# Causal attention in pairs of heads, with its fp32 products in four partition quarters

## The chip, the cores and the metric

The kernel runs on one core of a Trainium2 chip. The metric is the device time of one execution in microseconds (us).

## The reference, cut to what matters

The program is eight layers over x of 4 x 512 x 512: four pairs of an attention-like layer and a feed-forward layer, each added to x through a tanh gate. The change touches only the attention of the last pair: 16 heads of width 32, causal, with the context both as keys and as values and no projections.

```python
def _mha(q, k, v):          # q = layernorm(x), k = v = ctx_2048, 4 x 512 x 512 each
    scores = einsum('bhqd,bhkd->bhqk', qh, kh) / sqrt(32)
    scores = where(ki <= qi, scores, -10000.0)
    attn = softmax(scores, axis=-1)
    return einsum('bhqk,bhkd->bhqd', attn, vh)
x = x + tanh(g_xattn[3]) * _mha(layernorm(x), ctx_2048, ctx_2048)
```

## The kernel before, in words

All layers run one after the other on the one core, each in a stage with its own semaphores and a barrier at its end. The stage of the change is `attention_causal` (L2068), called by `layer3_xattn` (L2612) after the normalised x and the context have been turned and split into two fp16 parts (qT and kT, each 128 partitions x 2 parts x 4 chunks x 2048 tokens). What follows it, `int8_linear` and its preparation, waits for the barrier.

The work is cut into 64 items, an item being one head and one of the four sequences b of 512 tokens. The heads' rows are stacked by DMA: for each head, six DMAs on SP's queue (L2118, L2119) bring 32 partitions x 2048 tokens each into three 32-row groups of qs and ks, so that one product with 96 rows gives q times k in nearly full precision. Four head slots are there, and SP runs ahead: heads 0 to 2 before anything else, head + 3 while head is worked on. SP also carries the row shifts: two DMAs of 1 KB per item (L2132) that put the negated row maxima as two fp16 rows under the stack in qs. SP issues in the order of its program, so what stands behind a wait or behind other DMAs goes later.

For one item the engines do this:

- TensorE, `score_for_top` (L2175): four causal strips of scores, queries on the partitions, of 128 to 512 columns with a masking product of 128 columns each (L2180, L2182). It is done four items ahead.
- VectorE, `tops` (L2317): the maximum of each strip (L2325), then the shift as a high and a low fp16 number (L2329, L2331).
- TensorE, `turn_shift` (L2191) turns the shifts; ScalarE copies them (L2271); SP moves them into qs (L2132).
- TensorE, `score` (L2194): the scores again with keys on the partitions and the shift included (L2200, L2201), one item ahead. ScalarE takes the exponential in three pieces (L2279).
- TensorE, `mix` (L2205): exponentials in fp32 times 64 columns, 32 of values and 32 of ones, in four products of 512, 384, 256 and 128 columns (L2210). Rows 0 to 31 of the bank are the numerator, rows 32 to 63 the sums.
- VectorE copies the sums to a 32-partition quarter (L2336), ScalarE the numerator (L2287), and only then may the next mix write the same PSUM bank.
- VectorE takes the reciprocal of one 128-column quarter per item (L2339). Once per head GpSimd multiplies (L2160), TensorE turns the result with four fp32 transposes (L2217) and VectorE adds it to x in four operations (L2353).

The order on each engine is written out by hand; TensorE, ScalarE and VectorE have the middle heads in hardware loops (`Fori`), SP's and GpSimd's programs are unrolled.

The lines on which the change turns are these:

```python
sp.dma_start(qs[cols(m, HD), r, :], qT[cols(a, HD), lq, c, :]).then_inc(loaded[r], 16)      # L2118
sp.dma_start(qs[ROWS + l:ROWS + l + 1, head % R, b * S:(b + 1) * S],                        # L2132
             shiftT[cols(l, KT), b, :]).then_inc(shifted[b], 16)
j = pe.matmul(mixed_at[0:2 * HD, t * P:S], hv[:, a, b * KT + t, :],                         # L2210
              prob[:, b % 2, START[t]:START[t] + S - t * P], start=(t == 0), stop=(t == KT - 1))
dve.tensor_copy(sums[cols(b, HD), parity, :], mixed_at[HD:2 * HD, :])                       # L2336
```

## Time and profile before

| | us |
|---|---|
| median of 3 runs | 4185.96 (4181.95 to 4186.58) |
| the profiled execution, its own time | 4189.84 |
| its span, first to last instruction | 4188.1 |
| TensorE busy over the span | 3171.2 (76%) |
| VectorE busy | 2871.7 (69%) |
| ScalarE busy | 1891.7 (45%) |
| GpSimd busy | 743.7 (18%) |

The mean granted TensorE clock is 0.875 of full speed. Busy shares are means over many stages; the stage of the change has its own, about 320 us of the span. Matmul records overlap (the end of one is drawn after the start of the next), so the distance between starts tells what a product costs, and the record's length does not.

### The profile page before, as it was taken

How to read it: one execution, taken by the hardware profiler on the slowest of the kernel's cores; microseconds unless marked ns; L12 is line 12 of the kernel's file. 1: busy time of each engine (PE TensorE's matmuls, PEld its weight loads, DVE VectorE, ACT ScalarE, POOL GpSimd, SP SyncE). 2: the span in 40 equal slices, each digit the busy share in tenths (PEclk: the TensorE clock that was granted, in tenths of full speed). 3: DMA queues.
4: the chain of work that ended last, by engine and by line, in shares of the span. 5: the costliest groups of instructions: out<-in, count | busy, mean ns of one | idle time of the engine just before them, and what ended most of it. 6: DMA issues, size and time to landing. Idle time of an engine off the chain costs nothing. (4 is left out here: it accounts for less than half of the span.)

```text
span 4188.1 us, 67033 instructions
## 1 busy us (share of the span) xinstructions
PE 3171.2 (76%) x21144; PEld 1593.4 (38%) x21144; DVE 2871.7 (69%) x5255; ACT 1891.7 (45%) x2857; POOL 743.7 (18%) x611
## 2 busy tenths in 40 slices
PE   4999379988679999999952677868996217758982
PEld 2444234433345656556622333331222103224541
DVE  4222742336789999999938666247885886987877
ACT  2222122223279999999912333226773011434541
POOL 4222020001210000000040333020113201650112
PEclk9999579999799999999975788879998558978995
DMA  3000300010000000000021000102221200013201
GB/s 131 0 0 0 121 1 0 0 63 0 13 21 11 6 11 11 11 11 6 1 80 54 11 0 4 59 11 64 61 60 35 80 0 0 0 61 81 46 20 48
DMA packets 57392, 124.62 MB, mean 30 GB/s; under 512 B 12336, under 2 KB 19504, under 8 KB 55344
## 3 DMA queue, kind: packets, MB, share of 16 engines
q1 hardware_dynamic: 57264, 122.86, 9.9%
q8 instruction: 86, 1.41, 0.2%
q14 instruction: 42, 0.34, 0.0%
HBM read 72.37 MB, written 8.39 MB: 19 GB/s over the span
## 5 line engine op out<-in xcount | busy, mean ns | idle before, releaser
L998 DVE TENSOR_REDUCE s_top<-ps 128x1 f32<-128x512 f32 x1024 | 657.4, 684 | 35.0 <-PE ps L893 34.8
L967 ACT ACTIVATE s_prob<-ps,s_shift,m_sq 128x1024 int16<-128x1024 f32 x512 | 615.2, 1202 | 34.3 <-DVE s_shift L1006 34.2
L893 PE MATMUL ps<-s_ks,s_qs 128*128 128x512 f16 x1024 | 353.2, 387 | 64.7 <-issue 18.1
L898 PEld LDWEIGHTS ps<-ident,s_prob 128*128 128x128 f16 x4096 | 273.1, 98 | 123.7 <-DVE m_o L1016 53.1
L898 PE MATMUL ps<-ident,s_prob 128*128 128x128 f16 x4096 | 314.7, 220 | 0.7 <-ACT s_prob L967 0.5
L886 PE MATMUL ps<-s_ks,s_qs 128*128 128x512 f16 x1024 | 307.5, 382 | 0.9 <-ACT s_prob L967 0.5
L242 PE MATMUL ps<-ident,s_parts 128*128 128x128 f16 x1024 | 126.3, 300 | 225.3 <-POOL s_parts L233 223.0
L1519 PE MATMUL ps<-s_prob,s_hv 128*64 128x512 f32 x512 | 274.7, 619 | 0.2 <-ACT s_prob L1552 0.2
L973 ACT ACTIVATE s_probT<-ps 128x1024 f16<-128x1024 int16 x256 | 262.1, 1024 | 7.3 <-PE ps L898 6.9
L1552 ACT ACTIVATE s_prob<-s_prob,s_mbias,s_mscale 128x512 f32<-128x512 f32 x256 | 195.2, 806 | 96.5 <-DVE s_prob L1635 95.7
L558 DVE SCALAR_TENSOR_TENSOR s_prod<-ps,scale,s_silu 128x512 f32<-128x512 f32 x64 | 48.0, 751 | 229.9 <-ACT s_silu L542 229.9
L1635 DVE TENSOR_SCALAR s_prob<-ps 128x512 f32<-128x512 f32 x256 | 169.0, 689 | 51.5 <-PE ps L1524 49.5
L376 DVE TENSOR_TENSOR s_prod<-ps,s_masked 128x512 f32<-128x512 f32 x64 | 44.3, 692 | 218.6 <-POOL s_masked L352 218.6
L242 PEld LDWEIGHTS ps<-ident,s_parts 128*128 128x128 f16 x1024 | 94.0, 136 | 259.4 <-POOL s_parts L233 259.4
L222 ACT ACTIVATE s_parts<-s_rows 128x512 f16<-128x512 f32 x112 | 69.4, 629 | 256.5 <-DVE s_rows L253 192.1
L317 PE MATMUL ps<-m_cT,s_hid 128*128 128x512 f16 x768 | 175.6, 379 | 10.4 <-DVE s_hid L371 10.4
L305 PE MATMUL ps<-m_hT,m_cT 128*128 x768 | 177.1, 382 | 1.9 <-PEq L104 1.9
L1011 DVE CAST s_probT<-ps 128x1024 f16<-128x1024 int16 x256 | 174.4, 681 | 4.6 <-PE ps L898 4.6
L542 ACT ACTIVATE s_silu<-ps,scale 128x512 f32<-128x512 f32 x64 | 44.0, 687 | 258.1 <-PE ps L510 258.1
L233 POOL TENSOR_TENSOR s_parts<-s_rows,s_parts 128x512 f16<-128x512 f32 x112 | 137.6, 1261 | 125.0 <-ACT s_parts L222 124.8
L473 PE MATMUL ps<-ident,s_tern 128*128 128x128 f16 x384 | 45.3, 312 | 148.2 <-DVE s_tern L462 148.2
L2210 PE MATMUL ps<-s_prob,s_hv 128*64 128x512 f32 (+3 forms) x512 | 151.5, 439 | 2.7 <-ACT s_num L2287 2.6
(303 smaller groups left out, 6364.1 us busy)
## 6 DMA issues: line engine op xcount, KB each, us to landing
s_qs<-m_qT SPq DMA_DIRECT2D x144, 128.0 KB, 2.3
s_ks<-m_kT SPq DMA_DIRECT2D x144, 128.0 KB, 2.3
x_sb<-in_x SPq DMA_DIRECT2D x1, 4096.0 KB
s_rows<-in_ctx SPq DMA_DIRECT2D x16, 256.0 KB, 2.9
context_parts<-m_cT SPq DMA_DIRECT2D x1, 4096.0 KB, 17.2
m_nat<-in_L_ffn_W_up SPq DMA_DIRECT2D x4, 1024.0 KB, 9.5
m_nat<-in_L_ffn_W_gate SPq DMA_DIRECT2D x4, 1024.0 KB
m_nat<-in_L_ffn_W_down SPq DMA_DIRECT2D x4, 1024.0 KB
```

The costliest lines, as they stand in the source:

```text
L242: t = pe.transpose(k.ps16[:, u, cols(m, P)], parts[:, u, m // DC, cols(m % DC, P)], k.ident[:])
L305: i = pe.matmul(k.ps[:, n % A, :], cT[:, lw, c, e * D + f * P:e * D + (f + 1) * P], hT[:, lx, c, bass.ds(g * GT, GT)], start=(m == c == 0) ...
L317: i = pe.matmul(k.ps[:, YB + t, :], hid[:, n % Q, lh, cols(t, P)], cT[:, lw, f, cols(e, D)], start=(n == m == 0), stop=(n == UNITS - 1 and ...
L886: j = pe.matmul(pair(half)[:, m, :], qs[:, hb, bass.ds(t * P, P)], ks[:, hb, cols(2 * half + m, 512)], start=True, stop=True)
L893: pe.matmul(quarter_at(q), qs[:, hb, bass.ds(t * P, P)], ks[:, hb, cols(q, 512)], start=True, stop=True).then_inc(s.top_scored, 1)
L898: j = pe.transpose(turned(half, F16)[:, cols(m, P)], prob[:, u, cols(8 * half + m, P)].bitcast(F16), k.ident[:])
L967: act.activation(prob[:, u, cols(half, HALF)], pair(half).rearrange("p m n -> p (m n)"), ACT.Exp, bias=shift[:, u:u + 1], scale=sq[:, bass ...
L973: act.activation(probT[:, u, 8:16, :].rearrange("p m n -> p (m n)"), turned(1, I16), ACT.Copy).then_inc(s.half1_copied, 1)
L998: dve.tensor_reduce(top4[:, u, q:q + 1], quarter_at(q), AX.X, ALU.max).then_inc(s.top_read, 1)
L1011: dve.tensor_copy(probT[:, u, 0:8, :].rearrange("p m n -> p (m n)"), turned(0, I16)).then_inc(s.half0_copied, 1)
L1519: j = pe.matmul(k.ps[0:2 * HD, 4 + b % 2, :], hv[:, a, b * KT + t, :], prob[:, b % 2, t, :], start=(t == 0), stop=(t == KT - 1))
L1552: act.activation(prob[:, b % 2, t, :], prob[:, b % 2, t, :], ACT.Exp, bias=mbias[:, b * KT + t:b * KT + t + 1], scale=mscale[:, b * KT + t ...
```

## The change

Two heads are worked on together, so there are 32 items of a pair and a sequence. In `mix` each t now has four fp32 products of 32 columns in place of one of 64: values of head 0, values of head 1, ones for head 0, ones for head 1, written to the partition quarters 0, 32, 64 and 96 of the bank. The values are taken from ctx directly, without GpSimd's copies. ScalarE moves both the sums and the numerators out, 64 partitions each; VectorE's copies of the sums are gone. The reciprocal and the quotient are taken on 128 x 512, once for four heads and one sequence (16 times in all), and the addition to x is one operation of 128 x 512. The shifts of both heads are made and turned together, and their bank is another. The loads are cut by sequence: twelve DMAs of 32 partitions x 512 tokens for a pair and a sequence, all of pairs 0 and 1 before the first shift, and those of a later pair behind the shifts of the item four before it. The order on TensorE interleaves mix, score and top in pieces. All engines' programs are unrolled.

```diff
 def attention_causal(k, qT, kT, ctx, gate):
     SCALE = float(HD) ** -0.5
     MASKED = -10000.0 / SCALE
     ONE = 1024.0
     S = D
     KT = S // P
     ROWS = 3 * HD
+    PAIRS = H // 2
+    ITEMS = PAIRS * B
+    OUTS = H // 4 * B
     START = (0, 512, 896, 1152)
...
+        qs = s.sb("qs", [P, 4, N], F16)
+        ks = s.sb("ks", [P, 4, N], F16)
+        ones = s.sb("ones", [P, HD], F32)
...
+        prob = s.sb("prob", [P, 2, 2, 1280], F32)
+        ntop = s.sb("ntop", [P, 2, 2, KT], F32)
+        shift = s.sb("shift", [P, 2, 2, 2, KT], F16)
+        shiftT = s.sb("shiftT", [4 * KT, B, P], F16)
+        num = s.sb("num", [P, B, S], F32)
+        sums = s.sb("sums", [P, B, S], F32)
+        inv = s.sb("inv", [P, S], F32)
         out = s.sb("out", [P, S], F32)
         top_at = [k.ps[:, 0, 0:P], k.ps[:, 0, P:3 * P], k.ps[:, 1, 0:3 * P], k.ps[:, 2, 0:4 * P]]
+        TOPS = (3, 0, 1, 2)
+        shift_at = k.ps16[0:4 * KT, 1, 6 * P:7 * P]
         mixed_at, turned_at = k.ps[:, 6, :], k.ps[:, 7, :]
+        def score_at(g):
+            return k.ps[:, 3 + g % 3, :]
+        def out_of(m):
+            pair, b = m // B, m % B
+            return pair // 2 * B + b if 0 <= m < ITEMS and pair % 2 else None
         @s.block.sync
         def _(sp):
-                for m, (lq, lk) in enumerate(((0, 0), (1, 0), (0, 1))):
-                    sp.dma_start(qs[cols(m, HD), r, :], qT[cols(a, HD), lq, c, :]).then_inc(loaded[r], 16)
-                    sp.dma_start(ks[cols(m, HD), r, :], kT[cols(a, HD), lk, c, :]).then_inc(loaded[r], 16)
...
+            def load(pair, b):
+                for j in range(2):
+                    head = 2 * pair + j
+                    c, a = head // 4, head % 4
+                    for m, (lq, lk) in enumerate(((0, 0), (1, 0), (0, 1))):
+                        for part, source, l in ((qs, qT, lq), (ks, kT, lk)):
+                            sp.dma_start(part[cols(m, HD), a, cols(b, S)], source[cols(a, HD), l, c, cols(b, S)]
+                                         ).then_inc(loaded[pair % 2][b], 16)
             sp.wait_ge(k.context_first, 16 * k.context_loads)
             sp.wait_ge(k.context_rest, 16 * k.context_loads)
+            for b in range(B):
+                load(0, b)
             sp.dma_start(ctx[:], k.ctx_in.rearrange("(t p) d -> p t d", p=P)).then_inc(s.ctx_loaded, 16)
+            for b in range(B):
+                load(1, b)
             sp.wait_ge(s.rows_cleared, 3)
+            for m in range(ITEMS):
+                pair, b = m // B, m % B
+                sp.wait_ge(s.shift_copied, m + 1)
+                for j in range(2):
                     for l in range(2):
+                        sp.dma_start(qs[ROWS + l:ROWS + l + 1, 2 * (pair % 2) + j, cols(b, S)],
+                                     shiftT[cols(2 * j + l, KT), b, :]).then_inc(shifted[b], 16)
+                if m >= B and pair + 1 < PAIRS:
+                    sp.wait_ge(s.scored, 6 * (m - B + 1))
+                    load(pair + 1, b)
         @s.block.gpsimd
...
+            for i in range(OUTS):
+                c, b = i // B, i % B
+                pool.wait_ge(s.inverted, i + 1)
+                pool.wait_ge(s.evacuated, 2 * ((2 * c + 1) * B + b + 1))
+                if i:
+                    pool.wait_ge(s.num_turned, i)
+                pool.tensor_tensor(out[:], num[:, b, :], inv[:], ALU.mult).then_inc(s.divided, 1)
         @s.block.tensor
         def _(pe):
+            def top(m, j):
+                pair, b = m // B, m % B
+                a = 2 * (pair % 2) + j
+                n = 2 * m + j
+                if j == 0:
+                    pe.wait_ge(loaded[pair % 2][b], 192 * (pair // 2 + 1))
+                for q in TOPS:
+                    if n and q != 1:
+                        pe.wait_ge(s.top_read, 4 * (n - 1) + (1 if q == 3 else 3 if q == 0 else 4))
+                    if q == 2 and m and j == 0:
+                        pe.wait_ge(s.shift_copied, m)
+                    W = (q + 1) * P
+                    pe.matmul(top_at[q], qs[0:ROWS, a, b * S + q * P:b * S + W], ks[0:ROWS, a, b * S:b * S + W],
+                              start=True, stop=False)
+                    pe.matmul(top_at[q][:, q * P:W], k.ident[:], later[:], start=False, stop=True
+                              ).then_inc(s.top_scored, 1)
+            def turn_shift(m):
+                pe.wait_ge(s.shift_ready, m + 1)
+                pe.transpose(shift_at, shift[:, m % 2, :, :, :].rearrange("p j l q -> p (j l q)"), k.ident[:]
+                             ).then_inc(s.shift_turned, 1)
+            def score(m, e, j):
+                pair, b = m // B, m % B
+                a = 2 * (pair % 2) + j
+                g = 6 * m + 2 * e + j
+                if e == j == 0:
+                    pe.wait_ge(shifted[b], 64 * (pair + 1))
+                if g >= 3:
+                    pe.wait_ge(s.exp_ready, g - 2)
+                for t in ((e,) if e < 2 else (2, 3)):
+                    at = score_at(g)[:, START[t] - START[e]:START[t] - START[e] + S - t * P]
+                    pe.matmul(at, ks[:, a, b * S + t * P:b * S + (t + 1) * P], qs[:, a, b * S + t * P:(b + 1) * S],
+                              start=True, stop=False)
+                    i = pe.matmul(at[:, 0:P], k.ident[:], laterT[:], start=False, stop=True)
+                i.then_inc(s.scored, 1)
-                    j = pe.matmul(mixed_at[0:2 * HD, t * P:S], hv[:, a, b * KT + t, :],
-                                  prob[:, b % 2, START[t]:START[t] + S - t * P], start=(t == 0), stop=(t == KT - 1))
...
+            def mix(m, t):
+                pair, b = m // B, m % B
+                if t == 0 and m:
+                    pe.wait_ge(s.evacuated, 2 * m)
+                pe.wait_ge(s.exp_ready, 6 * m + 2 * min(t, 2) + 2)
+                for rows, of in ((0, None), (2 * HD, ones)):
+                    for j in range(2):
+                        lhsT = ctx[:, b * KT + t, cols(2 * pair + j, HD)] if of is None else ones[:]
+                        i = pe.matmul(mixed_at[rows + j * HD:rows + (j + 1) * HD, t * P:S], lhsT,
+                                      prob[:, m % 2, j, START[t]:START[t] + S - t * P], start=(t == 0), stop=(t == KT - 1))
+                if t == KT - 1:
+                    i.then_inc(s.mixed, 1)
+            def turn_num(i):
+                pe.wait_ge(s.divided, i + 1)
+                if i:
+                    pe.wait_ge(s.added, i)
                 for q in range(KT):
+                    w = pe.transpose(turned_at[:, cols(q, P)], out[:, cols(q, P)], k.ident32[:])
+                w.then_inc(s.num_turned, 1)
+            pe.wait_ge(s.consts_ready, 3)
             pe.wait_ge(s.rows_cleared, 3)
+            for m in range(B):
+                top(m, 0)
+                top(m, 1)
+                turn_shift(m)
+            for e in range(3):
+                for j in range(2):
+                    score(0, e, j)
+            pe.wait_ge(s.ctx_loaded, 16)
+            for m in range(ITEMS + 3):
+                after, ahead = m + 1 < ITEMS, m + B < ITEMS
+                if after:
+                    score(m + 1, 0, 0)
+                    score(m + 1, 0, 1)
+                if ahead:
+                    top(m + B, 0)
+                if m < ITEMS:
+                    mix(m, 0)
+                if after:
+                    score(m + 1, 1, 0)
+                    score(m + 1, 1, 1)
+                if m < ITEMS:
+                    mix(m, 1)
+                if ahead:
+                    top(m + B, 1)
+                if out_of(m - 2) is not None:
+                    turn_num(out_of(m - 2))
+                if after:
+                    score(m + 1, 2, 0)
+                    score(m + 1, 2, 1)
+                if m < ITEMS:
+                    mix(m, 2)
+                    mix(m, 3)
+                if ahead:
+                    turn_shift(m + B)
         @s.block.scalar
         def _(act):
             act.preload_act_table(ACT.Exp)
+            def copy_shift(m):
+                pair, b = m // B, m % B
+                if pair:
+                    act.wait_ge(shifted[b], 64 * pair)
+                act.wait_ge(s.shift_turned, m + 1)
+                act.activation(shiftT[:, b, :], shift_at, ACT.Copy).then_inc(s.shift_copied, 1)
+            def exp(m, e, j):
+                g = 6 * m + 2 * e + j
+                width = (4 - e) * P if e < 2 else 3 * P
+                if e == 0 and m >= 2:
+                    act.wait_ge(s.mixed, m - 1)
+                act.wait_ge(s.scored, g + 1)
+                act.activation(prob[:, m % 2, j, START[e]:START[e] + width], score_at(g)[:, 0:width], ACT.Exp,
+                               scale=SCALE).then_inc(s.exp_ready, 1)
+            def evacuate(m):
+                pair, b = m // B, m % B
+                act.wait_ge(s.mixed, m + 1)
+                if pair >= 2 and pair % 2 == 0:
+                    act.wait_ge(s.divided, (pair // 2 - 1) * B + b + 1)
+                act.activation(sums[cols(pair % 2, 2 * HD), b, :], mixed_at[2 * HD:P, :], ACT.Copy).then_inc(s.evacuated, 1)
+                act.activation(num[cols(pair % 2, 2 * HD), b, :], mixed_at[0:2 * HD, :], ACT.Copy).then_inc(s.evacuated, 1)
+            for m in range(B):
+                copy_shift(m)
+            for m in range(-1, ITEMS):
+                for e in range(3):
+                    for j in range(2):
+                        if m + 1 < ITEMS:
+                            exp(m + 1, e, j)
+                if m >= 0:
+                    evacuate(m)
+                    if m + B < ITEMS:
+                        copy_shift(m + B)
         @s.block.vector
         def _(dve):
-                dve.tensor_copy(sums[cols(b, HD), parity, :], mixed_at[HD:2 * HD, :]).then_inc(s.sums_ready, 1)
-                v.later(dve.reciprocal(inv[:, parity, cols(quarter, P)], sums[:, parity, cols(quarter, P)]))
...
+            def tops(m, j):
+                n = 2 * m + j
+                for r, q in enumerate(TOPS):
+                    dve.wait_ge(s.top_scored, 4 * n + (3 if q == 0 else r + 1))
+                    dve.tensor_reduce(ntop[:, m % 2, j, q:q + 1], top_at[q], AX.X, ALU.max, negate=True
+                                      ).then_inc(s.top_read, 1)
+            def shifts(m):
+                dve.wait_ge(s.top_read, 8 * m + 8)
+                if m >= 2:
+                    dve.wait_ge(s.shift_turned, m - 1)
+                dve.tensor_scalar(shift[:, m % 2, :, 0, :], ntop[:, m % 2, :, :], 1.0 / ONE, None, ALU.mult
+                                  ).then_inc(s.hi_ready, 1)
+                dve.wait_ge(s.hi_ready, m + 1)
+                dve.scalar_tensor_tensor(shift[:, m % 2, :, 1, :], ntop[:, m % 2, :, :], 1.0 / ONE,
+                                         shift[:, m % 2, :, 0, :], ALU.mult, ALU.subtract).then_inc(s.shift_ready, 1)
+            def invert(i):
+                c, b = i // B, i % B
+                dve.wait_ge(s.evacuated, 2 * ((2 * c + 1) * B + b + 1))
+                if i:
+                    dve.wait_ge(s.divided, i)
+                dve.reciprocal(inv[:], sums[:, b, :]).then_inc(s.inverted, 1)
+            def add(i):
+                c, b = i // B, i % B
+                x = k.x[:, cols(b, KT), cols(c, P)]
+                dve.wait_ge(s.num_turned, i + 1)
+                dve.scalar_tensor_tensor(x, turned_at.rearrange("p (q n) -> p q n", q=KT), k.gate[:, gate:gate + 1],
+                                         x, ALU.mult, ALU.add).then_inc(s.added, 1)
...
+            for m in range(B):
+                tops(m, 0)
+                tops(m, 1)
+                shifts(m)
+            for m in range(ITEMS + 3):
+                if m + B < ITEMS:
+                    tops(m + B, 0)
+                if out_of(m - 1) is not None:
+                    invert(out_of(m - 1))
+                if m + B < ITEMS:
+                    tops(m + B, 1)
+                    shifts(m + B)
+                if out_of(m - 2) is not None:
+                    add(out_of(m - 2))
```

## Rows read from the trace of the kernel before

**Rows 1.** Busy time by stretch (us, PE, PEld, DVE, ACT, POOL, PEclk, DMA share, GB/s)

```profile
3759.00:3789.00 30.00, 7.29 (x36) 3.70 (x36) 21.89 (x27) 2.08 (x4) 2.97 (x7) 0.50 0.76 220
...
3800.00:3900.00 100.00, 97.97 (x602) 54.31 (x600) 86.64 (x199) 51.44 (x118) 9.74 (x11) 1.00 0.21 48
```

**Rows 2.** Waits of the stage from 3789 to 4068 (us in total, times, longest)

```profile
DVE s_sums L2336 <- PE ps L2210: 31.3, 60, 2.2
```

**Rows 3.** Timeline, one item and the start of the next (start, us, engine, line)

```profile
3926.80 2.37 PE L2210 MATMUL ps<-s_prob,s_hv 128*64 128x512 f32 x8
3926.83 1.69 DVE L2325 TENSOR_REDUCE s_ntop<-ps 128x1 f32<-128x128 f32 x4
...
3929.25 0.23 PE L2180 MATMUL ps<-s_ks,s_qs 96*128 96x128 f16 x1
...
3930.90 2.37 PE L2210 MATMUL ps<-s_prob,s_hv 128*64 128x512 f32 x8
```

**Rows 4.** Timeline of VectorE, first and last of 24 copies of the sums, 3799 to 3899

```profile
3799.59 0.68 DVE L2336 COPY s_sums<-ps 32x512 f32<-32x512 f32 x1 [1.31 <-PE ps L2210]
...
3898.59 0.68 DVE L2336 COPY s_sums<-ps 32x512 f32<-32x512 f32 x1 [0.41 <-PE ps L2210]
```

**Rows 5.** Groups by line, shapes kept apart (busy us, mean ns, idle before)

```profile
L2210 PEld LDWEIGHTS ps<-s_prob,s_hv 128*64 128x64 f32 x512 | 64.8, 136 | 81.0 <-issue 37.0 <-ACT s_prob L2279 24.1 <-ACT s_num L2287 3.7
...
L2339 DVE RECIPROCAL s_inv<-s_sums 128x128 f32<-128x128 f32 x64 | 60.6, 950 | 2.6
...
L2336 DVE COPY s_sums<-ps 32x512 f32<-32x512 f32 x64 | 43.8, 684 | 31.5 <-PE ps L2210 31.3
...
L2287 ACT ACTIVATE s_num<-ps 32x512 f32<-32x512 f32 x64 | 37.5, 586 | 29.8 <-DVE s_sums L2336 29.8
...
L2271 ACT ACTIVATE s_shiftT<-ps 8x128 f16<-8x128 f16 x64 | 17.1, 267 | 122.3 <-PE ps L2191 122.3
```

**Rows 6.** Timeline of the stage's start: SP's issues, and TensorE's first `score`

```profile
3759.47 0.59 SPq L2118 DMA_DIRECT2D s_qs<-m_qT  x1
...
3763.91 3.67 SPq L2118 DMA_DIRECT2D s_qs<-m_qT  x1
...
3768.75 0.59 SPq L2118 DMA_DIRECT2D s_qs<-m_qT  x1
...
3773.81 0.64 SPq L2118 DMA_DIRECT2D s_qs<-m_qT  x1
...
3780.43 10.40 SPq L2132 DMA_DIRECT2D s_qs<-s_shiftT  x8
...
3789.19 0.61 PE L2200 MATMUL ps<-s_qs,s_ks 128*128 128x512 f16 x1
```

**Rows 7.** Issues by source line (ns min/median/max): 128 KB, 1 KB and 64 KB

```profile
L2118 SPq DMA_DIRECT2D s_qs<-m_qT x48: 535/588/3674, 3759.5 to 4003.4; - x48
...
DMA to landing us min/median/max: 2.2/2.3/14.4
...
L2132 SPq DMA_DIRECT2D s_qs<-s_shiftT x128: 572/573/701, 3780.4 to 4052.9; - x128
...
L1493 SPq DMA_DIRECT2D m_qT<-s_parts x64: 585/597/670, 2902.2 to 3189.2; - x64
```

**Rows 8.** Timeline of TensorE in layer 2's attention, fp32 and fp16 products in turn

```profile
2900.09 1.07 PE L1519 MATMUL ps<-s_prob,s_hv 128*64 128x512 f32 x2
2901.09 0.39 PE L1524 MATMUL ps<-s_qs,s_ks 128*128 128x512 f16 x1
2901.41 1.07 PE L1519 MATMUL ps<-s_prob,s_hv 128*64 128x512 f32 x2
```

**Rows 9.** Timeline of the stage's end: last mix, last quotient, last addition

```profile
4064.80 2.37 PE L2210 MATMUL ps<-s_prob,s_hv 128*64 128x512 f32 x8 [1.46 <-ACT s_num L2287]
...
4075.71 1.26 POOL L2160 TENSOR_TENSOR s_out<-s_num,s_inv 128x512 f32<-128x512 f32 x1 [5.36 <-DVE s_inv L2339]
...
4078.24 1.13 DVE L2353 SCALAR_TENSOR_TENSOR x_sb<-ps,gate,x_sb 128x128 f32<-128x128 f32 x4 [2.66 <-PE ps L2217]
```

More of the change, by code:

```diff
@@ L2137, in _ @@
         @s.block.gpsimd
         def _(pool):
[L2139 to L2142 removed]
+            pool.memset(later[:], 0.0).then_inc(s.consts_step, 1)
+            pool.memset(laterT[:], 0.0).then_inc(s.consts_step, 1)
+            pool.memset(ones[:], 1.0).then_inc(s.consts_ready, 1)
```

248 lines of the change are left out of this document (7 added, 241 removed).

## The prediction

> **What bounds the kernel now.** I read the busy time by stretch first, to see where the stage lies and what is full in it. From 3800 to 3900 us TensorE is busy for 98 of 100 us at full clock, VectorE for 87, ScalarE for 51 [rows 1]. The stage is bound by TensorE, with VectorE close behind: VectorE waits for a mix 60 times, 31 us in all [rows 2]. The timeline shows one item: from the start of a mix to the next top, with the turn of a shift between, pass 2.45 us, top and score of the next take 1.65, and the next mix starts 4.10 us after the last [rows 3]. Items that carry a head's addition are longer: 23 intervals take 99.0 us, 4.30 each [rows 4]. Two items, so a pair, are 8.6 us now. SP's queue hides: the stage starts issuing at 3759.47, the first score comes at 3789.19 [rows 6], and per item there are 2 + 6/4 = 3.5 DMAs. One costs 5.06 us / 8 = 0.633 us of SP's time [rows 6], whatever its size: the medians are 0.588 us for 128 KB, 0.597 for 64 KB, 0.573 for 1 KB, each with some 0.05 us between two [rows 7]. That is 2.2 of 4.3 us.
>
> **SP's queue after the change.** The loads are cut into four, so each piece is 32 KB and there are four times as many. No row has a 32 KB piece; its bounds are 0.573 and 0.597 us [rows 7], so I take 0.633 with the gap.
> - Start: 48 pieces, ctx, 48 pieces stand ahead of the first shift: 97 x 0.633 = 61.4 us. Behind ctx the queue stood still before: the two issues from 3763.91 took 4.84 us where 1.27 is usual [rows 6], 3.6 us more, which I keep. Then four DMAs of shifts, 2.5 us, and 2.3 us to land [rows 7]. The first score starts at 3759.5 + 61.4 + 3.6 + 2.5 + 2.3 = 3829.3 against 3789.2 [rows 6]: **40 us late**. Nothing covers it; TensorE has only the tops of four items to do, which end some 30 us earlier. It then starts at half clock, as it did at this stage's start (0.50) [rows 1]: the first scores of a pair take 3.0 us in place of 1.5, and I take 0.2 more for what follows.
> - Steady state: an item of a pair with loads has 4 + 12 = 16 DMAs, 10.1 us. 24 of the 32 items are such. TensorE's item m needs the shifts of m + 1, which SP issues behind the loads of step m. So an item can't be shorter than 10.1 us on average from item 4 to 27, whatever TensorE saves. Before, that floor was 4.4 us per two items.
>
> **TensorE per pair.** Top and score are as before: each has 1280 + 512 columns per head at 2.4 GHz, 0.747 us (from the start of one top to the next mix, two of them and the change of shape take 1.65 us [rows 3]), 2.99 us for a pair.
> Mix: one fp32 product is two MATMUL records (8 for 4 products [rows 3]), two cycles per column each: 0.427 us for 512 columns. Before, two mixes are 2 x 2.13 = 4.27 us. Now there are 16 products of the same widths: 8.53 us if they run one by one, and 2.13 us if the four quarters always run together. No row shows two quarters at once, so these are the bounds. I take a value between, because of the two records: they lie in one quarter, so the second must follow the first, and products start in the order of the program (all records do). Then the second half of one product can only overlap the first half of the next: four products take 5 halves. For 512, 384 and the last two widths, which follow each other, that gives 5 x 0.427 + 5 x 0.320 + (4 x 0.213 + 5 x 0.107) = 2.13 + 1.60 + 1.39 = 5.12 us. The nearest row is the fp32 product itself, which keeps its two halves apart at 0.43 us.
> Change of shape of the products: in layer 2's attention an fp16 product (0.213) and an fp32 one (0.853) take 1.32 us, 1.07 of it columns [rows 8]: 0.25 us per round trip. There were two such trips per pair, now three: 0.77 us. Turned shifts 0.06, turned output 0.39 per pair of items, 0.2.
> One stall is new. The shift's bank is shared with the third strip, so top waits for copy_shift, which ScalarE does behind both copies out of the mix: 0.2 + 0.59 + 0.53 + 0.27 + 0.2 us after the mix [rows 5], 1.7 to 1.8, and TensorE has 1.3 to 1.4 us of work before that point: 0.4 us.
> Sum: 2.99 + 5.12 + 0.77 + 0.06 + 0.2 + 0.4 = **9.54 us per item**, against 8.6 for the same work.
>
> **VectorE, ScalarE, GpSimd.** VectorE loses 64 copies of the sums, 43.8 us [rows 5]; the reciprocals keep their 128 x 512 elements per head set. They come in one piece now, 4 x 0.85 = 3.4 us, in the four items of every second pair, between the two heads' tops. Such an item holds 1.69 + 3.4 + 1.69 + 0.42 = 7.2 us from the first top on [rows 3, 5], and TensorE, which then waits for the shift, has 7.8 us of its own in that stretch: hidden, but with no cover left if mix were short (then the item is 8.5 us). ScalarE has six exponentials, two copies, one shift copy, some 4.6 us of 9.5: hidden. GpSimd's 16 copies of values go, and hid anyway. The saving on VectorE is worth nothing, as TensorE and SP set the pace. Unrolling adds instructions to fetch; no row prices it, and I take nothing with a bound of 5 us.
>
> **Sum.** Item 0 starts at 3829.3 + 1.5 + 1.7 = 3832.5. By TensorE alone item 28 starts at 3832.5 + 28 x 9.54 = 4099.6. By SP: step 4 waits for the shift made in item 0, 3832.5 + 9.5 + 1.9 = 3843.9; 24 x 16 x 0.633 = 243.1 later its loads are out, 4086.9; the shifts of 28 land 4.8 later, 4091.7; item 28 starts at 4101.2. The two almost meet; the later one holds. The tail: items 28 to 30 have no tops, so TensorE waits for the copies out of the mix (0.9): 1.49 + 5.12 + 0.77 + 0.9 = 8.3 each, 24.9; the last is 7.0. Then the copies 1.4, the reciprocal 3.4, and from the quotient on 3.7 less the shorter addition [rows 9], 8.2 in all. End: 4101.2 + 24.9 + 7.0 + 8.2 = 4141.3. Before it was 4078.24 + 1.13 = 4079.4 [rows 9]. The stage is 62 us longer, and nothing after the barrier changes: 4189.8 + 62 = 4252 for the profiled execution. Its own time lies 3.9 us above the median, so the median goes to **4248**.
>
> **Rivals.**
> - *All four quarters run together.* Mix is 2.13 us and an item 6.6 us on TensorE, up to 8.5 where the reciprocal stands. SP's 10.1 us then bind from item 4: step 4 at 3841, loads out at 4084, item 28 at 4084 + 4.8 + 6.6 = 4095.5, tail 3 x 5.3 + 4 + 8.2 = 28: end 4124, 44 us longer, 4230. For it: the outputs are disjoint partitions. Against: the two halves. The Trainium skill (TensorE: Matmul & The Clock Gate, Part 3, Packing small matmuls) gives 2.38x for three column tiles and says that matmuls start and end in program order; no run here shows either, its speedup would point to this case and its order to my forecast.
> - *One after the other.* Mix is 8.53 us, an item 12.95: 3832.5 + 28 x 12.95 = 4195, tail 54: end 4249, 169 us longer, 4355. For it: no row shows an overlap, and every fp32 product of the trace keeps its 0.43 us.
> - *Halves overlap but the weight loads show.* The load of 64 fp32 columns has a record of 0.136 us [rows 5], which lies under a product now: eight records take 2.37 us where their columns alone are 2.13 [rows 3]. If a quarter's load waited for the start of the one before, 16 x 0.14 = 2.2 us come on top: 11.7 us an item, 4209, 130 us longer, 4315.
> - *Faster: a 32 KB piece costs SP far less.* Place: the 96 + 288 pieces that stand on the path above. With the quarters together the stage is 44 us longer at 0.633 us; it is even at 0.633 - 44/384 = 0.518 us. At a quarter of the price (0.16 us) the first score keeps its time, items are 6.6 and 8.5 us in turn, 7.6 in the mean, and the end is 3797 + 28 x 7.6 + 28 = 4038, 41 us shorter, 4145. Against: 1 KB costs as much as 128 KB [rows 7].
> - That the change doesn't do what it says is no rival: the number of DMAs is in the code.
>
> **How the numbers follow.** Halves in a chain 0.46, all four together 0.25, weight loads showing 0.10, one after the other 0.14, a cheap piece 0.05. The likeliest gives 4248. The range leaves out the last two, 0.19: it reaches from 8 us under the second (no stall behind ctx, the tail shorter) to 5 above the fourth's price, 4222 to 4320. A measurement of this kernel tells 0.2% (8 us) from no change. Faster has 0.04, the same 0.01, slower 0.95.
>
> **What the profile would show.** SP's issues without a gap from 3759 for some 65 us, then 16 per item; TensorE idle from about 3797 to 3829; the first score 40 us late. In a mix, the distance between starts tells the case: 0.43 us steps with two records in each, or four records at once, or eight 0.43 us steps. If SP's issues of 32 KB are well under 0.5 us apart, or the first score comes before 3800, I am wrong in the main step. If an item is 10.1 us in every case, SP binds; if it is 9.5 or 13, TensorE does.

## The result, and the profile after

The changed kernel takes **4241.69 us** (median of 4 runs, 4235.74 to 4243.42) against 4186.27 us before (median of 4, 4181.95 to 4189.05): ratio 1.0131, 95% interval 1.0113 to 1.0148. It is 55 us slower. Its profiled execution took 4235.74 us (span 4234.0), 6 us under its median.

The busy times of the whole span, from the first part of the page (the table of before holds its values):

```profile
PE 3132.0 (74%) x21624; PEld 1552.5 (37%) x21624; DVE 2803.7 (66%) x5031; ACT 1885.3 (45%) x2825; POOL 734.1 (17%) x595
```

Every engine does less than before, VectorE by 68 us, and the kernel is longer. The stage starts issuing at 3755.39 and its last addition ends at 4125.68 + 0.75 = 4126.4: 371.0 us, where before had 3759.47 to 4079.4 [rows 6, 9], 319.9. That is +51.1; the stage also starts 4.1 us earlier and what follows it is 1.1 us shorter, which gives the 45.9 us between the two profiled executions.

**The start.** SP's queue on the timeline of the changed kernel: its first issue, the one behind ctx, and the first shifts with those that follow without other work between.

```profile
3755.39 0.59 SPq L2121 DMA_DIRECT2D s_qs<-m_qT  x1
...
3786.64 5.09 SPq L2121 DMA_DIRECT2D s_qs<-m_qT  x1
...
3821.62 17.61 SPq L2137 DMA_DIRECT2D s_qs<-s_shiftT  x20
```

The first score, on TensorE's timeline:

```profile
3825.25 0.61 PE L2195 MATMUL ps<-s_qs,s_ks 128*128 128x512 f16 x1 [33.17 <-DMA s_qs<-s_shiftT]
```

It comes 69.9 us after the stage's first issue, where before had 29.7 [rows 6]: 40.1 us later, with TensorE waiting 33.17 us for shifts that stand behind 96 pieces and ctx. The price of a piece, from the issues by source line:

```profile
L2121 SPq DMA_DIRECT2D s_qs<-m_qT x192: 507/590/5089, 3755.4 to 4085.4; - x192
L2121 SPq DMA_DIRECT2D s_ks<-m_kT x192: 575/591/1429, 3756.0 to 4086.0; - x192
...
DMA to landing us min/median/max: 1.8/1.8/13.3
```

32 KB cost SP 0.59 us like 1, 64 and 128 KB [rows 7]; only the landing is shorter, 1.8 for 2.3 us.

**The steady state.** SP's queue again, the shifts of four successive items; the twelve pieces of an item stand between them:

```profile
3899.04 2.51 SPq L2137 DMA_DIRECT2D s_qs<-s_shiftT  x4
...
3909.16 2.51 SPq L2137 DMA_DIRECT2D s_qs<-s_shiftT  x4
...
3929.96 2.51 SPq L2137 DMA_DIRECT2D s_qs<-s_shiftT  x4
...
3940.08 2.51 SPq L2137 DMA_DIRECT2D s_qs<-s_shiftT  x4
```

An undisturbed step is 10.12 us, 16 x 0.633. SP waits for nothing here; it issues all the time. TensorE in that stretch, from the turn of a shift to the score after the first mix:

```profile
3911.95 0.22 PE L2182 MATMUL ps<-ident,s_shift 128*16 128x128 f16 x1
3912.76 0.39 PE L2195 MATMUL ps<-s_qs,s_ks 128*128 128x512 f16 x1 [0.59 <-DMA s_qs<-s_shiftT]
...
3914.19 0.62 PE L2208 MATMUL ps<-s_prob,m_ctx 128*32 128x512 f32 x2
3914.21 0.62 PE L2208 MATMUL ps<-s_prob,s_ones 128*32 128x512 f32 x2
3914.65 0.60 PE L2208 MATMUL ps<-s_prob,m_ctx 128*32 128x512 f32 x2
3914.66 0.60 PE L2208 MATMUL ps<-s_prob,s_ones 128*32 128x512 f32 x2
3915.19 0.34 PE L2195 MATMUL ps<-s_qs,s_ks 128*128 128x384 f16 x1
```

This is the reading that my forecast hung on. The four products of 512 columns (eight records) take 1.00 us with a change of shape: the first records of all four start within 0.02 us, the second records of all four 0.46 us later. By the prediction's working one such product has 0.85 us of columns: all four quarters run together. The starts of ScalarE's copies of the sums give the length of an item: 6.54 us for each of the first four intervals, while shifts of the start are in store, and 10.43 in the mean of the 22 intervals from item 5 to 27 (6.8 to 13.9). TensorE needs 6.54 and gets 10.43. Its waits from 3750 to 4130 (us in total, times, longest):

```profile
PE ps L2195 <- DMA s_qs<-s_shiftT: 75.5, 23, 33.2
```

The busy time by stretch (columns as in [rows 1]) shows the idle start, and a steady stretch beside that of [rows 1]:

```profile
3785.00:3828.00 43.00, 6.77 (x34) 3.28 (x33) 5.09 (x16) 2.49 (x7) 0.00 (x0) 0.50 0.43 137
...
3900.00:4000.00 100.00, 73.51 (x622) 34.44 (x626) 52.61 (x107) 39.84 (x85) 5.09 (x4) 0.84 0.15 38
```

TensorE is busy for 74 of 100 us where it was 98, and in the mean is granted 0.84 of full speed where it had 1.00: after its longer waits it is back at 1.2 GHz for a while, as in the idle stretch (0.50), where the score of 512 columns above has 0.61 us and not 0.39. That costs little, since SP sets the pace.

**VectorE and the tail.** The groups of the reciprocal and of the sums copy, which is ScalarE's now (busy us, mean ns, idle before), and VectorE's timeline at the end:

```profile
L2322 DVE RECIPROCAL s_inv<-s_sums 128x512 f32<-128x512 f32 x16 | 53.5, 3345 | 10.6 <-ACT s_num L2284 9.7 <-POOL s_out L2159 0.9
...
L2283 ACT ACTIVATE s_sums<-ps 64x512 f32<-64x512 f32 x32 | 19.0, 593 | 10.1 <-PE ps L2208 10.1
```

```profile
4119.78 3.35 DVE L2322 RECIPROCAL s_inv<-s_sums 128x512 f32<-128x512 f32 x1 [0.88 <-POOL s_out L2159]
...
4125.68 0.75 DVE L2328 SCALAR_TENSOR_TENSOR x_sb<-ps,gate,x_sb 128x512 f32<-128x512 f32 x1 [1.98 <-PE ps L2218]
```

VectorE lost 64 copies of 0.68 us [rows 5] and 7 us of reciprocals, and none of it shows in the time.

### The profile page after: what moved, and what is told of

Read it like the earlier page. It is cut to its first block and busy times, and to the rows that moved or that the text cites. A ratio compares the mean times of both kernels' runs of the same rounds, so it can differ in the third digit from the quotient of the medians.

```text
span 4234.0 us, 66870 instructions
## 1 busy us (share of the span) xinstructions
PE 3132.0 (74%) x21624; PEld 1552.5 (37%) x21624; DVE 2803.7 (66%) x5031; ACT 1885.3 (45%) x2825; POOL 734.1 (17%) x595
## 5 line engine op out<-in xcount | busy, mean ns | idle before, releaser
L2304 DVE TENSOR_REDUCE s_ntop<-ps 128x1 f32<-128x512 f32 (+3 forms) x256 | 106.7, 481 | 156.5 <-PE ps L2177 156.4
L2275 ACT ACTIVATE s_prob<-ps 128x384 f32<-128x384 f32 (+1 forms) x192 | 90.9, 522 | 179.2 <-PE ps L2197 179.1
L542 ACT ACTIVATE s_silu<-ps,scale 128x512 f32<-128x512 f32 x64 | 44.0, 687 | 258.2 <-PE ps L510 258.2
## 6 DMA issues: line engine op xcount, KB each, us to landing
m_nat<-in_L_ffn_W_up SPq DMA_DIRECT2D x4, 1024.0 KB, 10.1
```

## The experiments

Kernel n below is the kernel of experiment n; experiment 9 stands behind 4, which it completes. My theory after the result: SP's queue makes both the late start and the pace of the items, and the four quarters run at once. The rivals: TensorE's new products or waits set the pace, whatever SP does; or the quarters' products interleave only because of the order in which they are written. All times below are medians, with the ratio to the kernel before run beside them (4184.65 us for the first four, 4188.35 for the next four, 4187.05 for the last two). The table brings their stages together: from SP's first issue to the end of the last addition, to the first score, and the mean item from 5 to 27 (starts of the sums copies; before and its two variants have other items). Stages and items are those of the profiled executions, which can lie some microseconds off the medians.

| kernel | median us | stage | to first score | item 5 to 27 |
|---|---|---|---|---|
| before | 4186.27 | 319.9 | 29.7 | |
| after | 4241.69 | 371.0 | 69.9 | 10.43 |
| start uncut | 4206.59 | 340.5 | 36.1 | 10.62 |
| and later loads in halves | 4138.48 | 271.8 | 36.1 | 7.50 |
| a third of the loads on ScalarE's queue | 4160.18 | 294.1 | 49.5 | 7.80 |
| before, loads cut | 4298.67 | 429.7 | 53.7 | |
| before, loads cut and spread | 4255.14 | 389.0 | 53.8 | |
| halves, one quarter | 4327.60 | 460.1 | 36.1 | 13.19 |
| halves, balanced | 4125.76 | 257.1 | 36.1 | 6.80 |
| balanced, grouped | 4119.07 | 250.0 | 36.1 | 6.58 |
| balanced, by quarter | 4125.27 | 258.2 | 36.1 | 6.84 |
| balanced, one group | 4120.33 | 248.9 | 36.1 | 6.54 |

**1. The start uncut.** Pairs 0 and 1 come in 12 DMAs of 128 KB each (`load_wide` brings `count` sequences at once), as before the change; later pairs stay cut in four.

```diff
-            for b in range(B):
-                load(0, b)
+            load_wide(0, 0, B)
             sp.dma_start(ctx[:], k.ctx_in.rearrange("(t p) d -> p t d", p=P)).then_inc(s.ctx_loaded, 16)
-            for b in range(B):
-                load(1, b)
+            load_wide(1, 0, B)
```

> The changed kernel, but the loads of pairs 0 and 1 are uncut (12 DMAs of 128 KB each in place of 48 of 32 KB); the loads of later pairs stay cut in four. Theory (SP's issues stand on the path, 0.633 us each, at the start and in the steady state): the first score comes when the tops of four items are done, about 17 + 18 us after the stage's first issue and not 69.8, so some 34 us earlier; from item 5 on items keep their 10.4 us. Time 4242 - 34 = 4208 us. Rival (the start is not on the path, since the steady state catches up): no change, 4242. Rival (TensorE sets the pace of the items): also 4208, but the items of 10.4 us would not follow SP's steps.

Measured: 4206.59 us (4205.58 to 4208.47), ratio 1.0053 (1.0037 to 1.007). The first score on TensorE's timeline waits for no DMA any more:

```profile
3792.36 0.27 PE L2190 MATMUL ps<-ident,s_shift 128*16 128x128 f16 x1 [1.31 <-DVE s_shift L2322]
3792.57 0.61 PE L2203 MATMUL ps<-s_qs,s_ks 128*128 128x512 f16 x1
```

It comes 36.1 us after the stage's first issue, 33.8 earlier than after, and the median is 35.1 lower; the items keep nearly their length (10.62 for 10.43), so that between the two profiled executions the stage is 30.5 shorter. The start was a cost of its own, which the items do not make up.

**2. Later loads in halves.** The start as in 1, and the twelve DMAs of a pair's two sequences go together, of 64 KB, every second item: the same bytes in 144 issues fewer than in 1, 10 DMAs per item instead of 16.

```diff
-                if m >= B and pair + 1 < PAIRS:
-                    sp.wait_ge(s.scored, 6 * (m - B + 1))
-                    load(pair + 1, b)
+                if m >= B and pair + 1 < PAIRS and b % 2 == 0:
+                    sp.wait_ge(s.scored, 6 * (m - 2))
+                    load_wide(pair + 1, b, 2)
```

> As e1_start_whole, and the loads of later pairs are cut in two only (12 DMAs of 64 KB every second item): 10 issues per item, 6.3 us of SP. Theory (SP is the bound): items 5 to 27 fall from 10.4 us to what TensorE and VectorE need, 6.54 us where no reciprocal stands and about 8.5 where one does, 7.5 in the mean: 23 x 2.9 = 67 us less on top of the 34: 4141 us, faster than both kernels. Rival (TensorE's halves in a chain, 9.5 us an item): 4242 - 34 - 23 x 0.9 = 4187. Rival (the four quarters don't run together and only the start was late): about 4208.

Measured: 4138.48 us (4134.8 to 4146.19), ratio 0.9896 (0.988 to 0.9913). The issue time was the brake on the items too: 68 us between 1 and 2. Without the cut into quarters the rest of the change is worth 46 us against before. The items take 6.5 us, and most of those with a reciprocal 8.1, where the prediction gave 8.5 for a short mix.

**3. A third of the loads on ScalarE's queue.** The loads are as many and as small as after; four of the twelve of an item are issued by ScalarE (`load_keys`), at the start too.

```diff
+                            if part is ks and m:
+                                continue
                             sp.dma_start(part[cols(m, HD), a, cols(b, S)], source[cols(a, HD), l, c, cols(b, S)]
...
+                    if m >= 2 and m + 6 < ITEMS:
+                        load_keys((m + 6) // B, (m + 6) % B)
```

> The changed kernel with the same 32 KB pieces, but four of the twelve of each item are issued on ScalarE's queue in place of SP's. Same bytes, same packets. Theory (it is SP's issue time, not the transfers): start 64 + 1 issues in place of 97, 20 us earlier; 12 issues per item on SP, 7.6 us, beside VectorE's 8.5 in every second group of four: 8.05 in the mean in place of 10.4, 55 us less: 4242 - 75 = 4167. ScalarE has 4.6 + 2.5 = 7.1 us an item. Rival (the DMA engines need 10 us for the many small packets of an item, whoever issues them): no change, 4242.

Measured: 4160.18 us (4156.8 to 4161.59), ratio 0.9939 (0.9923 to 0.9956). SP's steps on its timeline, now of 12 issues:

```profile
3873.91 2.52 SPq L2139 DMA_DIRECT2D s_qs<-s_shiftT  x4
...
3881.84 2.51 SPq L2139 DMA_DIRECT2D s_qs<-s_shiftT  x4
...
3889.73 2.51 SPq L2139 DMA_DIRECT2D s_qs<-s_shiftT  x4
```

7.9 us apart, where 12 x 0.633 is 7.6. Bytes, sizes, landing and the number of DMAs are those of after; only who issues them differs, and 82 us go. So it is not the transfers or their count in the DMA engines, but what one engine can issue on its queue; whether the 0.59 us are the engine's own or its queue's, no run separates.

**4. Before, with its loads cut in four.** Nothing else of the change.

```diff
-                    sp.dma_start(qs[cols(m, HD), r, :], qT[cols(a, HD), lq, c, :]).then_inc(loaded[r], 16)
-                    sp.dma_start(ks[cols(m, HD), r, :], kT[cols(a, HD), lk, c, :]).then_inc(loaded[r], 16)
+                    for b in range(B):
+                        sp.dma_start(qs[cols(m, HD), r, cols(b, S)], qT[cols(a, HD), lq, c, cols(b, S)]).then_inc(loaded[r], 16)
+                        sp.dma_start(ks[cols(m, HD), r, cols(b, S)], kT[cols(a, HD), lk, c, cols(b, S)]).then_inc(loaded[r], 16)
```

> The kernel before with one part of the change alone: each load cut in four by sequence (24 DMAs of 32 KB per head in place of 6 of 128 KB). Theory (0.633 us per issue whatever its size): 73 issues ahead of the first shift in place of 19, first score 24 us later; 32 issues per head, 20.3 us, against 17.4 that TensorE needs: the loads of head 15 are out at 4073 + 2.3 and two heads and the tail are left: stage 38 us longer, 4186 + 38 = 4224. Rival (a 32 KB issue costs a quarter of a 128 KB one): no change, 4186.

Measured: 4298.67 us (4295.56 to 4299.38), ratio 1.0271 (1.0254 to 1.0289): slower, as SP's theory has it, but by 114 us where I had reckoned with 39. SP's timeline, one head of it:

```profile
3950.80 8.68 SPq L2133 DMA_DIRECT2D s_qs<-s_shiftT  x8
3959.52 0.56 SPq L2119 DMA_DIRECT2D s_qs<-m_qT  x1
...
3974.68 1.28 SPq L2133 DMA_DIRECT2D s_qs<-s_shiftT  x2
```

A head takes 23.9 us: 24 pieces, 15.2, and 8.7 for eight shifts that would issue in 5.1. While the 24 pieces go out TensorE gets no shift, so no new one is made in time; when SP comes back to the shifts it has to wait for them in its turn, 63.5 us in 18 waits over the stage (SP's own waits, 3830 to 4150):

```profile
SPq L2133 <- ACT s_shiftT L2272: 63.5, 18, 4.2
```

I had counted SP's issue time and not that a block of 24 starves those who make its next work.

**9. The same, with the pieces spread**: six after each item's two shifts. It is to tell whether the block is what I missed in 4.

```diff
-                if head + 3 < H:
-                    load(head + 3)
+                    if head + 3 < H:
+                        load(head + 3, (b,))
```

> As e4_before_cut (the kernel before, loads cut in four), but the 24 pieces of a head don't stand in one block behind its eight shifts: six pieces follow the two shifts of each item. e4_before_cut took 4299 where 4224 were expected; in its trace a head takes SP 15.2 us for the pieces and 8.7 us for eight shifts, 23.9 in all, where 32 issues alone are 20.3. Theory (in the block of 15.2 us no shift goes out, TensorE runs out of items, and the shifts that come after it are made one by one at TensorE's pace while SP waits): spread, an item is 8 x 0.633 = 5.06 us and nothing more; the loads end at 3809 + 263 = 4072, two heads and the tail are left: 4186 + 38 = 4224 us. Rival (the pieces themselves are dearer than 0.633 us in this kernel, or slow TensorE's operands): no change, 4299.

Measured: 4255.14 us (4252.18 to 4258.46), ratio 1.0163 (1.0146 to 1.0179). SP's steps are now

```profile
4002.22 1.28 SPq L2133 DMA_DIRECT2D s_qs<-s_shiftT  x2
...
4007.31 1.28 SPq L2133 DMA_DIRECT2D s_qs<-s_shiftT  x2
```

5.09 us, 8 x 0.636: SP hardly waits any more while it has pieces to issue (1.9 us in four waits), and 44 us of experiment 4 are gone. It is between both expectations. The 31 us that are left above 4224 come from my count of the end: from the end of the last pieces, 4078.9, to the end of the stage, 4147.1, it takes 68 us, since three heads and not two are still to do there, where I had 45; and the steps took 269 us for my 263. Those two make 30 of the 31.

**5. All in one quarter.** Kernel 2 with all four products of a strip written to quarter 0. It leaves out the sums and the second head's numerator as results of their own; the number and width of the products are the same.

```diff
-                        i = pe.matmul(mixed_at[rows + j * HD:rows + (j + 1) * HD, t * P:S], lhsT,
-                                      prob[:, m % 2, j, START[t]:START[t] + S - t * P], start=(t == 0), stop=(t == KT - 1))
+                        i = pe.matmul(mixed_at[0:HD, t * P:S], lhsT,
+                                      prob[:, m % 2, j, START[t]:START[t] + S - t * P],
+                                      start=(t == 0 and rows == 0 and j == 0), stop=(t == KT - 1 and rows > 0 and j == 1))
```

> e2_halves, but all four fp32 products of a strip write the first partition quarter (the sum of the four stands there, and the sums and the second head's numerator are left out). Same products, same widths, same 32 columns. Theory (what makes them fast is that four quarters run at once): 16 products take 8.53 us in place of 2.13, an item 6.5 + 6.4 = 12.9 us, hiding the reciprocals: 28 items x (12.9 - 7.5) + 4 x 6.4 = 177 us more, 4138 + 177 = 4315 us. Rival (32 columns are fast by themselves, wherever they go): no change, 4138.

Measured: 4327.60 us (2 runs, 4327.17 and 4328.03), ratio 1.0334 (1.0315 to 1.0353). The strip of 512 on TensorE's timeline:

```profile
3903.07 1.90 PE L2207 MATMUL ps<-s_prob,m_ctx 128*32 128x512 f32 x4
3904.81 1.88 PE L2207 MATMUL ps<-s_prob,s_ones 128*32 128x512 f32 x4
3906.62 0.34 PE L2194 MATMUL ps<-s_qs,s_ks 128*128 128x384 f16 x1
```

3.55 us where it is 1.00 in four quarters, and an item without reciprocal 12.88 instead of 6.54: 6.34 us more, against 8.53 - 2.13 = 6.40 of the prediction's working. The overlap is complete, and it goes with the partition quarter; 32 columns alone do not bring it. In quarter 0 the four products also add into the same addresses of the bank. That different addresses alone would bring an overlap is unlikely: in after, the first strips of the two heads' scores, products over all quarters into two banks, start 0.28 us apart (3912.76 and 3913.04), and their 512 + 128 columns alone are 0.27. Four different places in one quarter were not tried.

Items with a turned output (the four transposes of a quotient on TensorE) take 13.32 to 13.46 us here, 0.4 to 0.6 more than 12.88, though the reciprocals are hidden. The expectation, 4315, had left that out.

**6. Balanced.** Kernel 2 with each reciprocal in two halves of 256 columns over successive items, with a fifth buffer for sums and numerators. The turned outputs are spread with them, one in every second item in place of four in a row and then none.

```diff
-                dve.reciprocal(inv[:], sums[:, b, :]).then_inc(s.inverted, 1)
+                dve.reciprocal(inv[:, halves], sums[:, i % (B + 1), halves]).then_inc(s.inverted, 1)
```

> e2_halves with the reciprocals of 128 x 512 cut into two halves that stand in two successive items, so that every item has one (sums and numerators kept in five buffers). Theory (in e2_halves VectorE's reciprocal of 3.4 us between the two heads' tops lengthens every second group of items from 6.54 to 8.1-8.5 us): all items 6.54, 22 x 0.96 = 21 us less than 4138: 4117. Rival (the long items come from SP's 10 issues per item or from the turned output): no change, 4138.

Measured: 4125.76 us (4124.85 to 4129.8), ratio 0.9855 (0.984 to 0.9871): 12.7 us under kernel 2, where I had 21. The 8.1 us items are gone: from 3830 to 4000 TensorE waits 4.3 us in all for VectorE's shifts (13 waits, the longest 0.3), where in kernel 2 it waited 19.0 (20, 1.8). But half of the items take 7.0 or 7.1 rather than 6.54. They are those with a turned output:

```profile
3875.34 0.60 PE L2218 MATMUL ps<-ident,s_out 128*128 128x128 f32 x4
3875.78 0.27 PE L2195 MATMUL ps<-s_qs,s_ks 128*128 128x256 f16 x1
```

The next one starts at 3888.92, two items later. From its start to the next score it takes 0.44 us, and the items between, with their half of a reciprocal too, stay at 6.50 to 6.64. My 21 us had left the turned outputs out; the 1.74 us more of VectorE in each item do not show in its length.

**7. Grouped.** Kernel 6 with mix 0 and mix 1 next to each other, so that there are two changes of shape per item and not three.

```diff
                 if m < ITEMS:
                     mix(m, 0)
+                    mix(m, 1)
                 if after:
                     score(m + 1, 1, 0)
                     score(m + 1, 1, 1)
-                if m < ITEMS:
-                    mix(m, 1)
```

> e6_balanced with mix 0 and mix 1 one behind the other on TensorE, so that its products change shape twice per item and not three times. Theory (a round trip costs 0.25 us): 32 x 0.25 = 8 us less than e6_balanced. Rival (the change of shape hides behind waits for the shift): no change against e6_balanced.

Measured: 4119.07 us (5 runs, 4117.97 to 4122.16), ratio 0.9838 (0.9824 to 0.9851): 6.7 us under kernel 6, or 0.21 us per item; undisturbed items fall from 6.54 to 6.30. The 0.25 us per round trip of [rows 8] holds here. This version beats both kernels, before by 1.6%. Its two kinds of item take 6.26 to 6.43 and, with a turned output, 6.75 to 6.97. By stretch (columns as in [rows 1]), kernel 2 and then kernel 7:

```profile
3850.00:3950.00 100.00, 89.52 (x929) 45.11 (x933) 73.30 (x149) 56.94 (x125) 6.33 (x5) 1.00 0.23 56
```

```profile
3850.00:3950.00 100.00, 95.64 (x1019) 51.31 (x1021) 84.74 (x176) 62.66 (x139) 10.19 (x8) 1.00 0.27 65
```

**8. By quarter.** Kernel 6 with the products of the last two strips written quarter by quarter: both strips' values of head 0, then of head 1, and so on, in place of strip by strip.

```diff
+                for rows, of in ((0, None), (2 * HD, ones)):
+                    for j in range(2):
+                        for t in (2, 3):
+                            lhsT = ctx[:, b * KT + t, cols(2 * pair + j, HD)] if of is None else ones[:]
+                            i = pe.matmul(mixed_at[rows + j * HD:rows + (j + 1) * HD, t * P:S], lhsT,
+                                          prob[:, m % 2, j, START[t]:START[t] + S - t * P], start=False, stop=(t == KT - 1))
...
-                    mix(m, 2)
-                    mix(m, 3)
+                    mix_last_two(m)
```

> e6_balanced with the eight products of the last two strips ordered by quarter: 256 and 128 columns of quarter 0, then of quarter 1, and so on. Theory A (products start in the order of the program, and one whose quarter is busy holds the ones behind it): each 128-column product waits for the 256-column one of its quarter: 4 x 0.427 + 0.213 = 1.92 us in place of 0.64, 1.28 us an item, 32 x 1.28 = 41 us more than e6_balanced. Theory B (every quarter takes its products by itself, whatever stands in front in the others): no change against e6_balanced.

Measured: 4125.27 us (2 runs, 4123.61 and 4126.93), ratio 0.9851 (0.9833 to 0.9869): kernel 6's time. TensorE's timeline:

```profile
3904.64 0.42 PE L2220 MATMUL ps<-s_prob,m_ctx 128*32 128x256 f32 x2
3904.67 0.42 PE L2220 MATMUL ps<-s_prob,s_ones 128*32 128x256 f32 x2
3904.89 0.39 PE L2220 MATMUL ps<-s_prob,m_ctx 128*32 128x256 f32 x2
3904.91 0.39 PE L2220 MATMUL ps<-s_prob,s_ones 128*32 128x256 f32 x2
3905.10 0.28 PE L2220 MATMUL ps<-s_prob,m_ctx 128*32 128x128 f32 x2
```

The 256-column products of all four quarters start together although a 128-column product stands between each two of them in the program; that of head 0 (first in the last row) starts 0.46 us after them. Each quarter takes its own products in order, and does not wait for what stands ahead in another quarter.

**10. One group.** Kernel 7 with all four strips in one group, one change of shape and back per item.

```diff
-                if m < ITEMS:
-                    mix(m, 0)
-                    mix(m, 1)
...
                 if m < ITEMS:
+                    mix(m, 0)
+                    mix(m, 1)
                     mix(m, 2)
                     mix(m, 3)
```

> e7_grouped with all four strips of mix in one group at the item's end: one change of shape and back per item in place of two. Theory (a round trip costs 0.25 us and nothing else is touched): 8 us less than e7_grouped's 4119. Rival (TensorE then needs score 1 and score 2 before ScalarE has read the banks, and the tops come in one block, so it waits about a microsecond per item): 20 us or more above e7_grouped.

Measured: 4120.33 us (5 runs, 4113.28 to 4121.27), ratio 0.9835 (0.9822 to 0.9849). Neither expectation: the same as kernel 7 within the intervals. The first items do gain (6.02 against 6.30), and the items without a turned output too (6.08 to 6.16 against 6.26 to 6.43); but those with one take 6.90 to 6.97 where kernel 7 mostly has 6.75 to 6.84. Two items together take 13.05 us in kernel 10 and 13.05 to 13.24 in kernel 7. Of the 0.8 us between the two kinds 0.44 is the turned output; the rest stays open.

## Why the prediction was right or wrong, point by point

The time, 4241.69 us, lies in the range and 6 us from the forecast of 4248, and the sign and its reason were right. The likeliest case was not: it got near because SP's floor, which it also held, ends almost where its TensorE would have ended. The 6 us are partly luck as well: for the profiled execution the sum gave 4252 and 4235.74 was measured, 16 less, and the medians are closer only because the profiled execution of before lies 3.9 above its median and that of after 6.0 below its own.

- **SP's price of a piece** (0.633 us whatever the size): right. 0.59 us for 32 KB and steps of 10.12 us per 16. The rival "a 32 KB piece costs SP far less" is out.
- **The start, 40 us late**: right, 40.1 us. Of its terms the 97 pieces with the stop behind ctx took 66.2 us for my 65.0, and the shifts and their landing 3.6 for my 4.8. Experiment 1 puts its worth at 35 us by the medians and 30.5 by the stages.
- **TensorE's mix, "halves in a chain", 5.12 us**: this is the step that failed. I took the second record of a product to hold back the next product; the four quarters run both records side by side, so the columns take 2.13 us, the lower bound. The item on TensorE is 6.54 us, not 9.54; 3.0 of it is this term. Experiments 5 and 8 show it: 6.34 us between one quarter and four, and no cost of the order in which the quarters stand. I had set the fp32 product, which keeps its halves apart, above the rival's evidence, the disjoint output partitions; it tells of a single product only, not of its neighbours. What happened is the first rival, *all four quarters run together* with SP as the bound, given 0.25.
- **What the Trainium skill's page on TensorE gave** (TensorE: Matmul & The Clock Gate, Part 3, Packing small matmuls): its 2.38x for three column tiles pointed the right way; here four quarters save 6.34 of the 6.40 us that a complete overlap would. The rule of the same part of the Trainium skill that matmuls start and end in program order pointed to my forecast, and the starts in the rows of experiment 8 contradict it across quarters: there the measurement decides.
- **SP's floor of 10.1 us an item from item 4 to 27**: right, 10.43 in the mean. Step 4 began where the rival's case had it (81.4 us after the stage's first issue, case 81.5), but 24 steps took 249.9 us and not 243.1: undisturbed steps are 10.12 us, and in others single issues last 1.2 to 1.7 us (why stays open). That makes the 7 us between that case's stage (+44) and the one measured (+51.1). From the end of the loads to the end of the stage it gave 40.0 us; measured 39.8.
- **The profiled execution against the median**: the sum was for an execution 3.9 us above its median; the one profiled of after is 6.0 under its own. Of the 11.7 us between the rival's 4230 and 4241.69, 7 are the longer steps; the rest is between executions, and no row shows it.
- **Change of shape, 0.25 us a round trip**: right as far as it shows: 0.24 in kernel 7's undisturbed items, nothing visible in after, where SP binds.
- **The stall for the shift's bank, 0.4 us**: it is there where TensorE binds (0.41 us in experiment 5's item), and costs nothing in after.
- **VectorE's saving is worth nothing; a reciprocal makes an item 8.5 us if mix is short**: right. Both are hidden under SP in after, and with SP out of the way (kernel 2) such items take 8.1 us, some 0.5 of it the turned output that stands in the same items. Spreading both brings 12.7 us (experiment 6).
- **The tail**: I had 8.3 us an item and 8.2 from the last mix on. The last intervals are 5.17, 5.16, 5.65 and 4.41 us, as the rival had (5.3), again by the shorter mix; from the last sums copy, 4118.15, to the end it takes 8.3 us.
- **Unrolling, nothing with a bound of 5 us**: not tried by itself, and no run separates it.
- **The range**: its upper end, 4320, is 5 above the price of the third case of the list (weight loads showing, 4315), not of the fourth (4355), as the text says.

So the change joins two things. The partition quarters, and what goes with them, are worth 46 us (kernel 2 against before); the cut of the loads takes 103 us (after against kernel 2), 35 at the start and 68 in the items, by the medians. Without the overlap the narrow products would have been a loss: kernel 5 is 189 us slower than kernel 2.

## What to carry to other kernels

Count the DMAs that a queue issues per item before their bytes, and hold issues times the issue price against the item's time on the busiest engine; a piece that arrives sooner is no help if the engine's next wait stands behind it in the same queue. Where an issuer sends both the bulk loads and small transfers on which the loop depends, cut the loads no finer than needed, give part of them to another engine's queue, and put no block of them ahead of what makes the queue's own next work. Here the narrow products gained fully from being written to different partition quarters, fp32 too; then look at what was hidden behind them, and count every product left in the item, the turned output too.

## What the runs showed that I had not expected

- The four quarters take their products independently: both passes of an fp32 product overlap with those of the other quarters (3.55 to 1.00 us for four of 512 columns), and the order between quarters in the program does not matter (experiment 8).
- A block of 24 issues costs more than its own time: 8.68 us for the eight small DMAs behind it where 5.09 would do, because their source is made by engines that the block has stopped. Spread out, the same issues cost 44 us less in all (experiments 4 and 9).
- One change of shape fewer brought nothing measurable in kernel 10, though it did in kernel 7. What lengthens half of the items in kernels 6, 7 and 10 is first the turned output, 0.44 us on TensorE, and not the reciprocal: TensorE is busy for 95.64 of 100 us in kernel 7, VectorE for 84.74. In kernel 10 some 0.4 us more in those items has no cause that a run shows.
